# Moving typed projections and relation rows of 42 tiles into the first attention's pass

## The chip, the cores and the metric

The kernel runs on one core of a Trainium2 chip. The metric is the device time of one execution in microseconds. TensorE, VectorE, ScalarE, GpSimd and SyncE (SP) run their own programs and meet at semaphores.

## What is computed

The reference runs four graph layers over 6,250 nodes of 128 features and 100,000 edges, each with a residual and a norm: two convolutions with a linear layer, an attention of 8 heads, a second attention with types of nodes and edges, and a gated layer. The change touches what the third layer needs from the second one's output:

```python
def _decomp(x, nt, w_comp, w_basis):
    T = w_comp.shape[0]
    W = (w_comp @ w_basis).reshape(T, x.shape[-1], -1)
    h_all = jnp.einsum('ni,tio->tno', x, W)
    return h_all[nt, jnp.arange(x.shape[0])]
...
k = _decomp(node_feat, node_type, w_comp_k, w_basis_k).reshape(n, H, DK)
q = _decomp(node_feat, node_type, w_comp_q, w_basis_q).reshape(n, H, DK)
v = _decomp(node_feat, node_type, w_comp_v, w_basis_v).reshape(n, H, DK)
kt = jnp.einsum('nhi,thij->tnhj', k, relation_att)[edge_type, src]
```

The values are treated as the keys are, with `relation_msg`. So every node gets a typed key, query and value (a sum over four basis products, weighted by its type's coefficients), and keys and values are multiplied by eight relation matrices.

## The kernel before

**Tiles.** The nodes are 49 tiles of 128 (`NT`); the edges, sorted by their target, are 832 chunks of 128, taken in 104 *halves* of 8 chunks. Eight halves are a *window* (13 in all); softmax maxima are scanned window by window. The stages follow each other with a barrier between them (`new_stage`): sort, first convolution, second convolution, first attention (`attention_pass("gat", ...)`), typed projections (lines 2315 to 2499), second attention (`attention_pass("hgt", ...)`), nodes, gated layer, output.

**The first attention's pass** (lines 1708 to 2292, four programs written out by hand). For half n:
- GpSimd (`gathers`, line 757) issues 8 indirect DMAs, 128 rows each, into one of four row buffers, once the half four before it is scored and spilled.
- VectorE (`half`, line 2227) makes the one-hot of the table (2203), multiplies the messages of half n - 12 by their exponentials (2129), adds the sums of half n - 13 (805, two additions), then waits for the gathered rows of half n and scores them (2209 to 2217). In the first halves of a window it scans maxima (2143 to 2180).
- TensorE (`half`, line 2011) looks up the table for half n (1975), then weighs half n - 12 in two parts (`weigh`: clearing, 793, and products, 796). At a window's first half it transposes keys and scores (1960, 1962), at the fourth it transposes back.
- ScalarE (`half`, line 1910) makes the edge one-hots of half n - 12 (1875, 1878) and its denominators (1882), waits until the rows of half n have landed, and issues their spill to memory (1929). At a window's first half it copies scores and keys first; at the fourth it makes the exponentials first (1900).
- SP loads rows for the one-hots (1822) twelve halves ahead and reloads spilled rows (1829).

`LAG` is 12: when the gathers are over, twelve halves remain to be weighed. That is the tail.

**Node steps.** `ThirdNodes` (lines 1573 to 1706) finishes one node tile per two halves, from half 24 on, for 45 of the 49 tiles; the last four are finished together behind the tail. An even half (b = 0) has VectorE's step (1635 to 1664: divide, add, normalize, for three different tiles) and TensorE's transpose (1701), which waits for VectorE's step of that half; an odd half (b = 1) has a copy and a square root on ScalarE (1683, 1685) and TensorE's product with a weight (1705). The tile that an even half's VectorE step completes lies in `x_cur`. Each engine's node step stands at the end of its half: on ScalarE behind the spill's issue, on TensorE behind the second `weigh`.

**The stage behind** (lines 2315 to 2499) takes all 49 tiles, in seven groups of seven, software-pipelined. For a tile: ScalarE copies the features (2450); TensorE transposes them (2401); ScalarE copies them down (2456); TensorE makes three products of 512 columns for k, v, q, each in its own PSUM bank (2408); ScalarE scales the first 128 columns of each (2471); VectorE adds the other three, nine sums in all (2379), its copies of coefficients (2367) ahead; TensorE transposes k and v (2416), ScalarE copies them (2462); TensorE makes eight products of 256 columns out of 32 rows each, one row group after another, into four banks (2426); ScalarE copies the four banks to a staging buffer (2479); SP stores it as 1 MB (2353). GpSimd has one operation (2360). `q_tab`, the queries, stays in SBUF for the second attention.

The weights, coefficients and relation blocks for that stage are loaded and prepared in the first window of the first attention's pass (`weights`, `type_tables`, `priorities`).

## Time and profile before

| | |
|---|---|
| median of 3 runs | 7558.73 us (7551.57 to 7559.55) |
| the profiled execution's own time | 7554.35 us |
| its span, first to last instruction | 7552.5 us |
| mean granted TensorE clock | 0.775 of full speed |
| TensorE busy | 4910.9 us (65%) |
| VectorE busy | 4682.7 us (62%) |
| ScalarE busy | 3188.4 us (42%) |
| GpSimd busy | 4883.0 us (65%) |
| bytes moved by DMA | 925.24 MB |

Times below are microseconds from the span's start. The engines are PE (TensorE; PEld its weight loads), DVE (VectorE), ACT (ScalarE), POOL (GpSimd) and SP; a q behind the name means the engine's sequencer. An f32 product is two matmul instructions in the trace. A group of the timeline holds several instructions that stand together, with the time from the start of its first to the end of its last. The busy share of one engine says little by itself in a kernel of stages; each stage has its own limit.

### The profile page before, as it was taken

The page shows a single profiled execution, that of the slowest core. Times are in us where ns is not written, and L with a number is a line of the kernel's source. Part 1 is how long each engine was busy: PE and PEld are TensorE (multiplying, and loading weights), DVE is VectorE, ACT ScalarE, POOL GpSimd, SP SyncE. Part 2 cuts the span into 40 slices and gives each one's busy share as a digit, 9 for nine tenths or more (in the row PEclk, how much of TensorE's full clock was granted, in tenths as well). Part 3 has the DMA queues.
Part 4 walks back from the last instruction along what each step waited for, and adds up shares of the span by engine and source line. Part 5 has one row for each costly group of instructions (what it writes and reads, how often), then busy time and mean ns, then how long its engine had stood idle before and what let it go on. Part 6 is the DMA issues. An engine that isn't in the chain of part 4 may idle for free. (4 is left out here: it accounts for less than half of the span.)

```text
span 7552.5 us, 95692 instructions
## 1 busy us (share of the span) xinstructions
PE 4910.9 (65%) x26906; PEld 3728.8 (49%) x26906; DVE 4682.7 (62%) x12437; ACT 3188.4 (42%) x7393; POOL 4883.0 (65%) x4968
## 2 busy tenths in 40 slices
PE   8999801666676777774365655856656666777774
PEld 6777601444444455553254544435555543555553
DVE  8999801555554577775456666645666566566666
ACT  0222200444443444442244444746665642555553
POOL 0677775777776777774777773047777700777774
PEclk9776655888887888886566666967887787899997
DMA  1333201222223222223666665567777822766665
GB/s 29 79 82 79 58 2 28 52 55 55 56 55 48 53 56 55 56 55 56 168 180 183 183 183 118 195 196 230 231 230 224 221 69 82 217 209 210 209 208 146
DMA packets 817681, 925.24 MB, mean 123 GB/s; under 512 B 120147, under 2 KB 656219, under 8 KB 816923
## 3 DMA queue, kind: packets, MB, share of 16 engines
q0 software_dynamic: 198144, 441.54, 23.4%
q1 hardware_dynamic: 395118, 365.43, 16.2%
q10 hardware_dynamic: 223916, 112.15, 5.1%
q8 instruction: 245, 4.01, 0.2%
q14 instruction: 258, 2.11, 0.1%
HBM read 724.85 MB, written 193.87 MB: 122 GB/s over the span
## 5 line engine op out<-in xcount | busy, mean ns | idle before, releaser
L757 POOL DMA_INDIRECT arena<-t,d_src x2496 | 2441.0, 978 | 902.6 <-issue 759.2
L796 PE MATMUL ps<-arena 128*128 128x128 f32 (+2 forms) x8320 | 1779.4, 374 | 755.9 <-DMA arena<-t,d_src 623.5
L796 PEld LDWEIGHTS ps<-arena 128*128 128x128 f32 x8320 | 1567.2, 255 | 1015.7 <-issue 921.6
L805 DVE TENSOR_TENSOR arena<-arena,ps 128x512 f32 (+2 forms) x1040 | 835.4, 803 | 710.4 <-PE ps L796 656.9
L757 POOL DMA_INDIRECT arena<-t,d_typed x832 | 817.2, 982 | 488.8 <-issue 252.7
L721 POOL DMA_INDIRECT d_rec<-arena x784 | 789.0, 1006 | 442.7 <-issue 251.9
L2750 POOL DMA_INDIRECT arena<-t,s_dst x832 | 795.5, 956 | 295.6 <-issue 250.7
L793 PE MATMUL ps<-int_tmp 128*128 128x512 bf16 (+1 forms) x1664 | 554.7, 402 | 475.0 <-DVE arena L805 238.9
L1234 PE MATMUL ps<-arena 128*128 128x416 f16 x3328 | 770.4, 385 | 0.0
L1975 PE MATMUL ps<-arena 128*128 x2496 | 408.5, 296 | 451.7 <-ACT arena L1870 294.2
L1173 ACT ACTIVATE arena<-arena 128x128 f16<-128x128 f16 x1664 | 662.6, 480 | 6.9
L1975 PEld LDWEIGHTS ps<-arena 128*128 128x128 f32 (+1 forms) x2496 | 352.4, 204 | 518.9 <-issue 493.3
L1875 ACT ACTIVATE arena<-iota_row,d_lw 128x128 f32<-128x128 f32 x1664 | 506.5, 387 | 211.6 <-DMA arena<-t,d_src 167.6
L1193 DVE TENSOR_SCALAR arena<-iota_row,d_lw 128x128 f32<-128x128 f32 x1664 | 473.2, 360 | 79.4 <-DVE x_cur L1425 31.9
L1234 PEld LDWEIGHTS ps<-arena 128*128 128x128 f16 x3328 | 334.8, 114 | 249.7 <-issue 103.0
L1168 ACT ACTIVATE arena<-iota_row,arena 128x128 f16<-128x128 f32 x832 | 264.5, 391 | 426.3 <-PE ps L1236 409.5
L793 PEld LDWEIGHTS ps<-int_tmp 128*128 128x128 bf16 x1664 | 154.4, 110 | 581.6 <-DVE arena L805 308.8
L2779 ACT ACTIVATE arena<-iota_row,s_lo 128x128 f32<-128x128 f32 x832 | 254.4, 388 | 430.3 <-PE ps L796 430.3
L2836 DVE TENSOR_TENSOR ps<-ps,arena 128x512 f32<-128x512 f32 x208 | 145.3, 699 | 423.8 <-DMA arena<-t,s_dst 369.8
L2222 DVE TENSOR_TENSOR arena<-ps,arena 128x512 f32<-128x512 f32 x208 | 135.2, 687 | 404.0 <-DMA arena<-t,d_typed 357.6
L1202 DVE TENSOR_SCALAR arena<-arena 128x832 f16<-128x832 f16 x832 | 316.8, 442 | 0.0
L683 PEld LDWEIGHTS ps<-arena 128*128 128x128 f32 x1568 | 258.8, 254 | 53.1 <-issue 45.3
(451 smaller groups left out, 8054.2 us busy)
## 6 DMA issues: line engine op xcount, KB each, us to landing
spill<-arena ACTq DMA_DIRECT2D x208, 512.0 KB, 4.2
arena<-spill SPq DMA_DIRECT2D x208, 512.0 KB, 5.1
arena<-d_loT SPq DMA_DIRECT2D x208, 256.0 KB, 5.0
arena<-s_loT SPq DMA_DIRECT2D x104, 512.0 KB, 4.9
arena<-key_d SPq DMA_DIRECT2D x98, 512.0 KB
t<-arena SPq DMA_DIRECT2D x49, 1024.0 KB, 4.4
arena<-t,d_src POOLq DMA_INDIRECT x2496
arena<-t,d_typed POOLq DMA_INDIRECT x832
```

Of the source, the lines that this page charges most:

```text
L721: pool.indirect_dma_start(out=d_rec[:, :], out_offset=bass.IndirectOffsetOnAxis(ap=row[:, c:c + 1], axis=0), in_=d_recs[:, c, :], in_offse ...
L757: pool.indirect_dma_start(out=rows[r][:, i, :], out_offset=None, in_=table, in_offset=bass.IndirectOffsetOnAxis(ap=idx[:, 8 * n + i:8 * n ...
L793: nc.tensor.matmul(half[:, :, 0:self.width], zeros16[:, 0:P], self.blank, start=True, stop=False, skip_group_check=True)
L796: return nc.tensor.matmul(self.banks[i // 4][:, bass.ds(self.slot[i], self.width)], weights, rows, start=False, stop=False, skip_group_che ...
L805: nc.vector.tensor_tensor(at, at, got, ALU.add).then_inc(self.added, 1)
L1173: last = nc.scalar.activation(at_r[:, b, a, j], far[:, b, j], ACT.Relu, bias=places[:, 2 + 2 * a, at_c + j:at_c + j + 1], scale=places[:, ...
L1193: one_hot = nc.vector.tensor_scalar(at[:, s, :], iota_row[:, :], lw[:, 8 * n + i, 0:1], lw[:, 8 * n + i, 1:2], ALU.is_equal, ALU.mult)
L1202: nc.vector.tensor_scalar(at_q[:, b, j], iota_q, places[:, 0, at_c + j:at_c + j + 1], None, ALU.is_equal)
L1234: nc.tensor.matmul(place_bank(a, z), at_r[:, b, a, j], at_q[:, b, j, z * Q_W:(z + 1) * Q_W], start=False, stop=False, skip_group_check=True)
L1875: last = nc.scalar.activation(at[:, b, i], iota_row[:, :], ACT.Abs, bias=lw[:, 8 * n + i, 0:1], scale=-1.0)
L1975: last = nc.tensor.matmul(looked_up(b, z)[:, (i - 4 * z) * tab_w:(i - 4 * z + 1) * tab_w], hot_T[:, b, i * P:(i + 1) * P], source[:, bass. ...
L2750: pool.indirect_dma_start(out=rows[:, 8 * b + i, :], out_offset=None, in_=t4, in_offset=bass.IndirectOffsetOnAxis(ap=s_dst[:, 8 * n + i:8 ...
```

## The change

The nodes' class gets, for the tiles 0 to 41 (`MADE = NT - GT = 42`), the work of the stage behind. Tile u = m - 2 gets its typed projections, and tile v = m - 3 its relation rows, where m is the node step's number. In an even half TensorE makes the relation rows of tile v in five pieces and transposes the features of tile u; in an odd half it makes the four products of tile u and transposes k and v. All of it uses one buffer of 512 PSUM columns (`FULL`, the place of the looked-up table) and one of 256 (`UPPER`). TensorE's node step begins with a wait for the half's scores, and ends with one for the last copy (even half) or the last sum (odd half), since the next look-up writes `FULL`. ScalarE's node step is split: `scalar_between` stands behind the denominators, `scalar` behind the spill's issue. The queries are kept in the accumulators' columns and copied to `q_tab` in the stage behind, which keeps seven tiles, written out, without the copies of features and coefficients. SP gets a store a tile, behind a reload.

```diff
+            FULL, UPPER = ps[:, 0:512], ps[:, 768:1024]
+            PIECES = ((0, None), (1, 0), (2, None), (1, 1), (3, None))
...
+            def features(self, pe, u):
+                need(pe, self.rows_down, len(self.PIECES) * u - 1)
+                nc.tensor.transpose(self.UPPER[:, 0:P], of_tiles(x_cur, u), ident[:, :]).then_inc(self.x_up, 1)
+
+            def keys_up(self, pe, u):
...
+                pe.wait_ge(self.x_down, u + 1)
+                nc.tensor.matmul(self.FULL, self.xT, basis["k"], start=True, stop=True).then_inc(self.parts_up, 1)
+
+            def values_up(self, pe, u):
+                nc.tensor.matmul(self.UPPER, self.xT, basis["v"][:, 0:256], start=True, stop=True).then_inc(self.parts_up, 1)
+                pe.wait_ge(self.summed, SUMS * u + 4)
+                nc.tensor.matmul(self.UPPER, self.xT, basis["v"][:, 256:512], start=True, stop=True).then_inc(self.parts_up, 1)
+                nc.tensor.matmul(self.FULL, self.xT, basis["q"], start=True, stop=True).then_inc(self.parts_up, 1)
+
+            def raise_kv(self, pe, u):
+                pe.wait_ge(self.summed, SUMS * u + 6)
+                for m in range(2):
+                    last = nc.tensor.transpose(self.UPPER[:, m * P:(m + 1) * P], (self.k, self.v)[m], ident[:, :])
+                last.then_inc(self.kv_up, 1)
+
+            def relation(self, pe, u, i):
...
+                if i == 0:
+                    pe.wait_ge(self.kv_down, u + 1)
+                if i >= 2:
+                    pe.wait_ge(self.rows_down, len(self.PIECES) * u + i - 1)
+                g, a = self.PIECES[i]
+                of_g = slice(32 * g, 32 * g + 32)
+                for j, n in enumerate(("att", "msg")):
+                    if a is None or a == j:
+                        out_ap = self.FULL[:, 256 * j:256 * j + 256] if a is None else self.UPPER
+                        last = nc.tensor.matmul(out_ap, self.kv_T[of_g, j], rel[n][of_g, :], start=True, stop=True)
+                last.then_inc(self.rows_up, 1)
...
+            def bases(self, act, u):
...
+                for m in range(3):
+                    act.wait_ge(self.parts_up, 4 * u + (1, 2, 4)[m])
+                    nc.scalar.activation(self.kvq(u, m), self.part_of(m, 0), ACT.Copy, scale=coefficient(u, m, 0)).then_inc(self.based, 1)
...
+            def lower_rows(self, act, u):
+                need(act, self.stored[u % 2], 16 * (u // 2))
+                st = self.st[u % 2].rearrange("p (t a g f) -> p a t g f", t=TN, a=2, g=GROUPS_OF)
+                for i, (g, a) in enumerate(self.PIECES):
+                    act.wait_ge(self.rows_up, len(self.PIECES) * u + i + 1)
...
+            def sum_parts(self, dve, u):
+                for m in range(3):
+                    dve.wait_ge(self.based, 3 * u + m + 1)
+                    for q in range(1, NB):
+                        if m == 1 and q == 2:
+                            dve.wait_ge(self.parts_up, 4 * u + 3)
+                        if q > 1:
+                            dve.wait_ge(self.summed, SUMS * u + (NB - 1) * m + q - 1)
+                        nc.vector.scalar_tensor_tensor(self.kvq(u, m), self.part_of(m, q), coefficient(u, m, q), self.kvq(u, m), ALU.mult, ALU.add).then_inc(self.summed, 1)
+
+            def store(self, sp, u):
+                sp.wait_ge(self.rows_down, len(self.PIECES) * (u + 1))
+                number, = numbers(sp, u, 1)
+                sp.dma_start(t3_rows[bass.ds(P * number, P), :, :], self.st[u % 2].rearrange("p (t f) -> p t f", f=2 * D)).then_inc(self.stored[u % 2], 16)
+
+            def sync(self, sp, n):
+
+                for u in range(MADE):
+                    if n == (2 * u + 20 if u < MADE - 5 else min(2 * u + 23, HALVES - 1)):
+                        self.store(sp, u)
...
+            def scalar_between(self, act, m, b):
+                if b == 0 and 0 <= m - 3 < MADE:
+                    self.lower_kv(act, m - 3)
+                if b == 1:
+                    if 0 <= m - 2 < MADE:
+                        self.features_down(act, m - 2)
+                    self.scalar_step(act, m, [(h, t, 1) for h, t in ((3, m - 1), (1, m)) if underway(t)])
+
             def vector(self, dve, m, b):
+                if b == 1 and 0 <= m - 2 < MADE:
+                    self.sum_parts(dve, m - 2)
                 if b == 0:
+                    if 0 <= m - 3 < MADE:
+                        dve.wait_ge(self.kv_down, m - 2)
...
             def scalar(self, act, m, b):
-                if b == 1:
-                    self.scalar_step(act, m, [(h, t, 1) for h, t in ((3, m - 1), (1, m)) if underway(t)])
+                if b == 0 and 0 <= m - 3 < MADE:
+                    self.lower_rows(act, m - 3)
+                if b == 1 and 0 <= m - 2 < MADE:
+                    self.bases(act, m - 2)
...
+            def tensor(self, pe, m, b, n):
+                u, v = m - 2, m - 3
+                typed, related = 0 <= u < MADE, 0 <= v < MADE
+                if typed or related:
+                    pe.wait_ge(self.scored, 2 * n + 2)
+                if b == 0:
+                    if related:
+                        self.relation(pe, v, 0)
+                    if underway(m):
+                        self.tensor_step(pe, m, b, 1)
+                    if related:
+                        for i in range(1, len(self.PIECES)):
+                            self.relation(pe, v, i)
+                    if typed:
+                        self.features(pe, u)
+                    if related:
+                        pe.wait_ge(self.rows_down, len(self.PIECES) * (v + 1))
+                else:
+                    if typed:
+                        self.keys_up(pe, u)
+                    if underway(m):
+                        self.tensor_step(pe, m, b, 1)
+                    if typed:
+                        self.values_up(pe, u)
+                        self.raise_kv(pe, u)
+                        pe.wait_ge(self.summed, SUMS * (u + 1))
...
                         if live(lv):
                             edge_hots(WH * lv + lj, b)
                             denominators(lv, lj, b)
+                        if nodes:
+                            node_step(nodes.scalar_between, act, w, j)
...
+                for i, number in enumerate(numbers(sp, MADE, GT)):
+                    sp.wait_ge(kv_out, GROUPS_OF * (i + 1))
+                    sp.dma_start(t3_rows[bass.ds(P * number, P), :, :], kv_st(i)).then_inc(kv_dma[i], 16)
...
+                made = of_tiles(acc_att, 0, MADE, D + H).rearrange("p (t f) -> p t f", f=D + H)[:, :, 0:D]
+                nc.vector.tensor_copy(tiled(of_tiles(q_tab, 0, MADE)), made).then_inc(q_kept, 1)
```

## Rows read from the trace of the kernel before

**Rows 1.** Windows: us, each engine's busy us (x instructions), TensorE's granted clock, DMA share, GB/s.

```profile
3700.00:4600.00 900.00, 533.82 (x2789) 443.69 (x2789) 559.78 (x1529) 395.03 (x1044) 686.47 (x702) 0.66 0.67 182
4620.00:4733.00 113.00, 57.01 (x320) 48.77 (x320) 74.16 (x205) 57.09 (x156) 0.69 (x2) 0.70 0.35 74
4733.00:4975.00 242.00, 207.50 (x1225) 103.66 (x1225) 149.61 (x490) 176.27 (x489) 7.92 (x1) 0.97 0.62 213
2600.00:2800.00 200.00, 150.54 (x841) 109.02 (x842) 152.35 (x535) 97.76 (x294) 152.47 (x157) 0.83 0.21 55
5200.00:5600.00 400.00, 243.31 (x1499) 219.45 (x1497) 249.43 (x430) 243.91 (x497) 305.50 (x311) 0.80 0.78 230
```

**Rows 2.** Source line 757 in the first attention's pass: duration min/median/max, first and last start.

```profile
L757 POOL DMA_INDIRECT arena<-t,d_src x832: 944/945/1823, 3549.3 to 4619.4; - x167
```

**Rows 3.** Waits of the pass and its tail: us in all, times, longest.

```profile
DVE arena L2209 <- DMA arena<-t,d_src: 302.2, 83, 10.1
```

**Rows 4.** Timeline of the tail.

```profile
4673.70 0.33 PE L1701 MATMUL ps<-ident,w_sb 128*128 128x128 f32 x1 [1.87 <-DVEq L1628]
...
4690.07 0.40 PE L793 MATMUL ps<-int_tmp 128*128 128x272 bf16 x2
...
4691.46 1.09 PE L796 MATMUL ps<-arena 128*128 128x136 f32 x8
...
4694.83 1.29 DVE L2129 TENSOR_TENSOR arena<-arena 128x512 f32<-128x512 f32 x2 [0.74 <-DMA arena<-spill]
...
4694.83 2.44 ACT L1875 ACTIVATE arena<-iota_row,d_lw 128x128 f32<-128x128 f32 x8
...
4696.04 0.71 DVE L805 TENSOR_TENSOR arena<-arena,ps 128x544 f32 x1
...
4696.81 0.63 PE L793 MATMUL ps<-int_tmp 128*128 128x272 bf16 x2 [2.28 <-DVE arena L805]
...
4697.30 1.15 ACT L1878 ACTIVATE arena<-arena,ones 128x1024 f32<-128x1024 f32 x1
...
4698.35 0.24 ACT L1882 ACTIVATE arena<-arena 128x64 f32<-128x64 f32 x1
...
4699.50 2.02 PE L796 MATMUL ps<-arena 128*128 128x136 f32 x8
...
4702.32 0.16 DVE L1658 RECIPROCAL arena<-arena 128x1 f32<-128x1 f32 x1
...
4705.71 0.33 PE L1701 MATMUL ps<-ident,w_sb 128*128 128x128 f32 x1 [1.08 <-DVEq L1628]
```

**Rows 5.** Source lines of the stage behind: durations, first and last start; the store's landing.

```profile
L2479 ACT ACTIVATE arena<-ps x196: 592/602/619, 4743.2 to 4969.4; 128x512 f32<-128x512 f32 x196
...
L2379 DVE SCALAR_TENSOR_TENSOR arena<-ps,arena x441: 340/351/353, 4736.7 to 4964.9; 128x128 f32<-128x128 f32 x147
...
L2471 ACT ACTIVATE arena<-ps,arena x147: 367/394/416, 4736.2 to 4962.3; 128x128 f32<-128x128 f32 x147
...
DMA to landing us min/median/max: 4.4/4.4/6.2
```

**Rows 6.** Timeline of the stage behind, one tile: start, us, engine, line.

```profile
4852.24 2.74 PE L2408 MATMUL ps<-arena 128*128 128x512 f32 x6
...
4855.02 1.15 PE L2426 MATMUL ps<-arena 32*128 32x256 f32 x16
```

**Rows 7.** Lines of the pass: busy us, mean ns | idle before.

```profile
L2203 DVE TENSOR_SCALAR arena<-arena,iota_part 128x1024 bf16<-128x1024 bf16 x92 | 45.6, 496 | 9.4 <-DVE x_cur L1642 8.7 <-DVE arena L2191 0.2
```

**Rows 8.** Timeline of the tail's first halves, a window's own steps.

```profile
4642.23 1.11 PE L1960 MATMUL ps<-ident,arena 128*128 128x128 f32 x4 [3.38 <-ACT arena L1892]
...
4661.09 1.28 DVE L2177 TENSOR_TENSOR_SCAN arena<-arena,before 128x512 f32<-128x512 f32 x1
...
4663.07 1.28 ACT L1900 ACT_TABLE_LOAD   x1
...
4664.36 0.63 ACT L1900 ACTIVATE arena<-arena 128x512 f32<-128x512 f32 x1
```

More of the change, by code:

```diff
@@ new lines, in sync_tail @@
+            def sync_tail(self, sp):
+                for i in range(2):
+                    sp.wait_ge(self.stored[i], 16 * MADE // 2)
+            def scalar_between(self, act, m, b):
[5 more added lines that the diff above has]
+                    self.scalar_step(act, m, [(h, t, 1) for h, t in ((3, m - 1), (1, m)) if underway(t)])
@@ L2381, in first @@
-                def first(k):
-                    coefficients(k, 0)
-                    coefficients(k, 1)
-                    sums_of(k, 0)
-                def turn(k, more):
-                    for i in range(GT):
-                        if more or i + 2 < GT:
-                            coefficients(*tile_at(k, i + 2))
-                        if more or i + 1 < GT:
-                            sums_of(*tile_at(k, i + 1))
-                ahead(dve, first, turn)
+                            nc.vector.scalar_tensor_tensor(out_ap, ps[:, o_ps:o_ps + D], coefficient(MADE + i, m, q), kvq[:, i, m], ALU.mult, ALU.add).then_inc(summed, 1)
@@ L2403, in typed, with features @@
-                def typed(k, i):
-                    n = GT * k + i
-                    pe.wait_ge(xt_sb, n + 1)
+                def features(i):
+                    need(pe, kv_sb, i - 1)
+                    need(pe, xt_sb, i)
+                    nc.tensor.transpose(features_ps, of_tiles(x_cur, MADE + i), ident[:, :]).then_inc(xt_ps, 1)
+                def typed(i):
+                    pe.wait_ge(xt_sb, i + 1)
                     for m, name in enumerate("kvq"):
-                        need(pe, summed, SUMS * (n - 1) + 3 * m + 3)
+                        need(pe, summed, SUMS * (i - 1) + 3 * m + 3)
@@ L2428, in rows @@
                                 last.then_inc(kv_ps, 1)
-                def first(k):
-                    features(k, 0)
-                    features(k, 1)
-                    typed(k, 0)
-                def turn(k, more):
-                    for i in range(GT):
-                        raise_kv(k, i, 1 if more or i + 1 < GT else 0)
-                        if more or i + 1 < GT:
-                            typed(*tile_at(k, i + 1))
-                        if more or i + 2 < GT:
-                            features(*tile_at(k, i + 2))
-                        rows(k, i)
@@ L2443, in _ @@
-                ahead(pe, first, turn)
+                features(0)
+                features(1)
+                typed(0)
+                for i in range(GT):
+                    raise_kv(i)
+                    if i + 1 < GT:
+                        typed(i + 1)
+                    if i + 2 < GT:
+                        features(i + 2)
+                    rows(i)
             @block.scalar
             def _(act):
-                def features(k, i):
-                    n = GT * k + i
-                    need(act, xt_ps, n - GT + 1)
-                    nc.scalar.activation(x_new[:, i * D:(i + 1) * D], x_cur[:, bass.ds(D * n, D)], ACT.Copy).then_inc(x_rdy, 1)
@@ L2489, in turn @@
-                def turn(k, more):
-                    for i in range(GT):
-                        lower_kv(k, i)
-                        if more or i + 1 < GT:
-                            typed(*tile_at(k, i + 1))
-                        if more or i + 2 < GT:
-                            features_T(*tile_at(k, i + 2))
-                        rows(k, i)
-                        if more or i + 3 < GT:
-                            features(*tile_at(k, i + 3))
-                ahead(act, first, turn)
+                features_T(0)
@@ L2501, in build @@
+                features_T(1)
+                typed(0)
+                for i in range(GT):
+                    lower_kv(i)
+                    if i + 1 < GT:
+                        typed(i + 1)
+                    if i + 2 < GT:
+                        features_T(i + 2)
+                    rows(i)
         attention_pass("hgt", d_typed, t3, 2 * D, D, q_tab, D, False)
```

182 lines of the change are left out of this document (92 added, 90 removed).

## The prediction, made blind

> **What bounds the kernel now.** I read the windows of the stages first, then the gathers, the waits, and single halves of the timeline. The change touches two stages: the pass of the first attention, with its tail, and the stage behind it. The stage behind it takes 242 us, TensorE busy for 207 of them at the full clock [rows 1]; nothing is gathered there. The pass is GpSimd's: 832 gathers start between 3549.3 and 4619.4 us [rows 2], so a half (8 gathers) costs 1070.1 / 104 = 10.3 us. No engine holds it up: VectorE stands 302 us in 83 waits until gathered rows land [rows 3], 3.6 us each. Behind the last gather comes a tail of 113 us (12 halves that lag), in which nothing is gathered and the chain of engines sets the pace. The node step's transposes start at 4673.70 and, three steps of two halves later, at 4705.71 [rows 4]: 10.7 us for two halves, 5.3 a half.
>
> **What the change removes.** The stage's copies of rows, four a tile, run from 4743.2 to 4969.4 for 49 tiles [rows 5]. Less the last tile's own 1.5 us that is 224.7 / 48 = 4.68 us a tile; 42 tiles go: 42 x 4.68 = 196 us. Filling (10 us until the first row copy) and the last store (4.4 us [rows 5]) stay. The new copy of 42 q tiles, 5,376 columns, lies on VectorE behind its last sums, beside ScalarE's last row copies and the store; I count it as nothing, 6 us if that cover fails.
>
> **What it adds, and the loop that it closes.** Per tile and two halves of the pass: on TensorE one transpose, four products of 256 or 512 columns and two transposes in the odd half, and five pieces (eight products of 256 columns) in the even one; on ScalarE 1 + 3 + 1 + 5 activations; on VectorE 9 sums; on SP one 1 MB store. It is not their busy time that counts but their order. In the new ScalarE program the row copies (even half) and the bases (odd half) stand behind the half's edge one-hots and ahead of the next half's. They wait for TensorE's node section, which stands behind the half's two weighings, and these wait for the edge one-hots of the same half. So one-hots, weighing and node section come strictly one after another, half by half; up to now ScalarE's node step waited for nothing of its own half on TensorE but that one transpose. The loop, at the high and the low clock of TensorE:
> - One-hots and denominators: from 4694.83 to the end of the 1.15 us Relu that starts at 4697.30, plus 0.24: 3.7 us [rows 4].
> - Weighing: 4690.07 to 4692.55 = 2.5 us at the high clock, 4696.81 to 4701.52 = 4.7 us at the low one [rows 4].
> - Even section: the pieces share one 512-column buffer, so full piece, copy, full piece, copy, full piece, copy. A product of 512 f32 columns takes 2.74 / 3 = 0.91 us [rows 6] at a clock of 0.97 to 1, about 1.7 at the low one; a copy 0.60 [rows 5]; two handoffs 0.2. Three times 1.71 is 5.1 us, or three times 2.5 and 0.6 for the transpose and half piece squeezed between, 8.1.
> - Odd section: keys 0.9, base 0.4, three sums 1.06 (0.35 each [rows 5]), one sum of the values 0.35, the second half of the values 0.46, q 0.91, base 0.4, three sums 1.06, handoffs 0.5: 6.1 us; 8.0 at the low clock, where each product is longer.
>
> The row-group matter is weighed here. In the old stage eight products of 256 columns, the four row groups one behind the other, take 1.15 us together [rows 6]; one after another at 0.91 per 512 columns they would be 3.6. The new pieces take both products of one group, then hand over. I therefore take 3.6 in the sum above and not 1.15. The Trainium skill (TensorEngine Tiling (Array Packing), Key Properties) says that different row tiles execute in parallel, with which the 1.15 us agrees, and that a change of the tiling mode drains TensorE; the new order changes it several times a tile, and no row here prices that. With parallel pieces the three full ones would cost 0.3 us each and the even section 3.3 instead of 5.1.
>
> Even half, from the moment that TensorE leaves the odd section: ScalarE has left it 1.1 us earlier, with the last base, so its one-hots are ready at 2.6. VectorE needs 0.5 (one-hot of the table, 0.496 [rows 7]), 1.3 for the messages and 0.7 for the first addition: 2.8. Weighing ends at 5.3 (7.5 at the low clock). Meanwhile VectorE adds, scores (to 4.6) and does its node step of 3.4 us (4702.32 to 4705.71 in the tail [rows 4]), so the transpose of the even section can't start before 8.0; only the first full piece can. From there transpose 0.3, half piece 0.5, two full pieces and copies: 12.1. At the low clock the section starts at 7.5 and ends at 15.6. Odd half: 3.7 + 0.1 + 2.5 + 6.1 = 12.4, low clock 3.8 + 4.7 + 8.0 = 16.5. The look-up lies beside the one-hots in both.
> A window of eight halves adds: at its first half eight transposes (four in 1.11 us [rows 8]) and a copy of 512 columns (0.60 [rows 5]) ahead of the one-hots, 3 us; at the third VectorE's scans and carries (each scan 1.28 [rows 8]), 4; at the fourth the table load and the exponential ahead of the one-hots, 1.28 + 0.63 [rows 8] + 0.4 = 2.3; at the fifth the rescaling, 1.3; 11 in all with small change, 2.75 a tile.
> Two halves then take 24.5 + 2.75 = 27.2 us at the high clock and 34.9 at the low. The granted clock is 0.66 in this pass, where TensorE is busy for 59% of the time, 0.83 at 75%, 0.80 at 61% and 0.97 at 86% [rows 1]. The loop above keeps it busy for some 60 to 70%, so I take 0.8, and nearer to the high end than to the low: 29.5 us, 14.75 a half against 10.3.
>
> **The sum.** Node work begins at half 28, the new one at 29: 74 halves x (14.75 - 10.3) = +329. In the tail nine halves carry it, without look-up and scores' windows: 26.8 / 2 = 13.4 against 5.3, +73. The stage behind: -196. The gathers' ring lets GpSimd run four halves ahead, which shortens nothing once the loop is slower. SP: each store stands behind a reload and ahead of the one-hot rows of the half after next but one; its wait ends with TensorE's even section, and the next load is wanted over a half later: nothing. Together +206: the profiled execution's 7554.35 us become 7760; the median of the runs shown is 4.4 above it, so 7765.
>
> **The rivals.**
> - *GpSimd stays the bound* (the other side). Place: the two halves of a tile; price: none in the pass as long as they take less than 20.6 us, with the four buffers to smooth windows. For it: VectorE's 3.6 us of waiting a half, and busy shares of 44% (ScalarE) to 62% (VectorE) that leave room for all the added instructions. Against it: the one-hots, weighings and sections in series, 22.5 us even with every wait for VectorE left out (7.4 + 5.0 + 11.2 - 1.1). The time: -196 and some +50 in the tail: 7410. The point from which the change as a whole pays is a loop of (196 - 73) / 37 + 20.6 = 23.9 us. A version in which I overrate handoffs and sections, and the loop takes 22.5 to 24, gives 7500 to 7600.
> - *The low clock.* The loop has a pause of 2.6 to 3.7 us in each half, in which TensorE does only the look-up; if it falls to the low clock as often as in the pass now, all terms go to the low end: 74 x 7.15 + 9 x 10.8 - 196 = +430, 7985.
> - *The stores collide.* 42 stores of 1 MB join a pass whose DMA engines are busy 67% at 182 GB/s [rows 1]. The reloads of spilled rows have one half to land. If each store's 4.4 us [rows 5] fell on the chain, +185 on the forecast: 7950. Against it: a slower loop moves the same bytes in more time, and the second attention shows 230 GB/s. The Trainium skill (DMA: Bandwidth & Descriptors, SWDGE vs HWDGE vs iDMA) says that an engine takes its software and hardware queues in turn, so gathers would share with the stores; that is this rival's mechanism, and no row here shows such a queue switch.
>
> **How the numbers follow.** Forecast case (the loop, mixed clock) 0.66; low clock 0.12; stores on the chain 0.05; a loop near the break-even 0.09, of which 0.05 ends below, 0.03 level and 0.01 above; GpSimd still the bound 0.08. All terms at the high clock give 74 x 3.3 + 9 x 7 - 196 = +111, 7670; the range goes 50 lower for handoffs that are taken too long, and up to 7930, short of the low clock's 7985. A measurement of this kernel can tell about 0.2%, 15 us. Faster by more 0.13, within 0.03, slower 0.84.
>
> **What would show it.** Right: gathers with idle time that a score ends, some 14 to 15 us a half from half 29 on; ScalarE's one-hots (line 1875 before) that wait for nothing but its own row copies, and TensorE's first clearing of a half waiting for ScalarE; a tail of 170 to 200 us; a stage behind of 45 to 50 us; a clock near 0.8 in the pass. Wrong: gathers still at 10.3 us a half; waits for stores or reloads in the pass; even sections well under 5 us.

## The result, and the profile after

The changed kernel takes 7918.01 us in the median of 4 runs (7917.37 to 7920.96), the kernel before 7557.26 (7551.57 to 7559.55, 4 runs on the same chip): a ratio of 1.0485, 95% interval 1.0472 to 1.0497. The forecast was slower, and its range of 7620 to 7930 holds the time, near its end; its centre, 7765, is 153 us short. What follows is about those 153 us, and about whether the work could be placed where it costs nothing.

The gathers' line in the profile after, as in [rows 2]: first the 832 of the first attention, then the line of the whole program, whose second row is the second attention. The columns are duration in ns (min/median/max), then first and last start in us.

```profile
L757 POOL DMA_INDIRECT arena<-t,d_src x832: 942/945/1800, 3544.2 to 5067.3; - x167
...
L757 POOL DMA_INDIRECT arena<-t,d_typed x832: 949/953/1950, 5342.4 to 6411.8; - x167
```

The second attention's gathers take the same 1069 us as before, but begin at 5342.4; in the kernel before that row reads:

```profile
L757 POOL DMA_INDIRECT arena<-t,d_typed x832: 949/953/1823, 4976.4 to 6045.9; - x167
```

So 366.0 us are lost by then, and no more behind. The pass's gathers stretch from 1070.1 to 1523.1 us. The row copies of the stage behind (now line 2592, 28 of them; 196 in [rows 5]) say what came back:

```profile
L2592 ACT ACTIVATE arena<-ps x28: 591/600/617, 5308.2 to 5335.5; 128x512 f32<-128x512 f32 x28
```

From the first to the last of them it is 27.3 us instead of 226.2: 198.9 back, 196 forecast. From the pass's first gather to the first row copy it is 1764.0 instead of 1193.9: 570.1 lost, 402 forecast. The stage's term held; the whole miss lies in the pass and its tail.

Windows of the pass, of the tail and of the stage behind (columns as in [rows 1]):

```profile
3900.00:5000.00 1100.00, 709.02 (x2937) 505.83 (x2937) 523.97 (x1478) 418.93 (x1108) 512.05 (x524) 0.66 0.50 141
5067.00:5287.00 220.00, 136.61 (x570) 99.47 (x569) 99.37 (x269) 89.60 (x241) 0.95 (x1) 0.69 0.28 80
5300.00:5340.00 40.00, 29.74 (x173) 14.40 (x171) 23.78 (x64) 24.15 (x61) 6.44 (x1) 0.93 0.53 182
```

No engine is full: TensorE is busy 64% of the pass, GpSimd 47% (76% before), and the DMA share fell from 0.67 to 0.50. That is how a series of short steps looks. The waits of 3900 to 5000 us (us in all, times, longest):

```profile
POOL arena L757 <- DMA spill<-arena: 395.3, 55, 11.0
ACT arena L1695 <- PE ps L1671: 303.1, 96, 8.9
DVE arena L1708 <- ACT arena L1683: 243.1, 64, 10.9
ACT arena L1683 <- PE ps L1644: 213.4, 32, 8.2
PE ps L793 <- issue: 195.1, 53, 6.0
```

GpSimd waits for buffers of the ring to come free (first row). ScalarE waits for TensorE's pieces (L1671) and keys (L1644), VectorE for ScalarE's bases (L1683), and TensorE, at the clearing that opens a weighing (L793), for "issue", that is for nothing that another engine did. The last row was not in the forecast.

One tile in the timeline, first its odd half, then its even one (start, duration, engine, line, idle before and what ended it):

```profile
4533.64 2.43 ACT L2035 ACTIVATE arena<-iota_row,d_lw 128x128 f32<-128x128 f32 x8
4534.66 1.15 PE L2140 MATMUL ps<-arena 128*128 x8 [1.14 <-ACT arena L1695]
4537.16 0.24 ACT L2042 ACTIVATE arena<-arena 128x64 f32<-128x64 f32 x1
4538.98 0.61 PE L793 MATMUL ps<-int_tmp 128*128 128x272 bf16 x2 [3.17 <-issue]
4539.39 2.02 PE L796 MATMUL ps<-arena 128*128 128x136 f32 x8
4543.47 1.22 PE L1644 MATMUL ps<-arena 128*128 128x512 f32 x2
...
4548.42 2.43 ACT L2035 ACTIVATE arena<-iota_row,d_lw 128x128 f32<-128x128 f32 x8
4551.19 0.71 DVE L805 TENSOR_TENSOR arena<-arena,ps 128x544 f32 x1
4551.94 0.24 ACT L2042 ACTIVATE arena<-arena 128x64 f32<-128x64 f32 x1
4553.88 0.61 PE L793 MATMUL ps<-int_tmp 128*128 128x272 bf16 x2 [2.11 <-issue]
4554.29 2.02 PE L796 MATMUL ps<-arena 128*128 128x136 f32 x8
4558.05 1.13 PE L1671 MATMUL ps<-arena 32*128 32x256 f32 x4
4563.84 0.60 ACT L1695 ACTIVATE arena<-ps 128x512 f32<-128x512 f32 x1 [1.89 <-PE ps L1671]
4564.34 1.85 ACT L2035 ACTIVATE arena<-iota_row,d_lw 128x128 f32<-128x128 f32 x6
```

This is the loop that the forecast described: one-hots, weighing, section, and the next half's one-hots at the section's end, 14.78 + 15.92 = 30.7 us for a tile. Between the last denominator (4537.40, 4552.18) and the clearing lie 1.58 and 1.70 us in which neither ScalarE nor TensorE works for the half. There TensorE's own queue loads the half's eight slot numbers into registers:

```profile
L160 PEldq TENSOR_LOAD <-d_tile x129: 587/1022/2362, 3906.2 to 4998.3; - x129
```

These rows mix two kinds of load that take turns. The look-up's takes 0.59 us each time (64 of them, 0.60 at most); the weighing's, also of eight numbers, takes 1.0 to 2.4 us, 1.6 in the mean of 65. The two of the tile above fill the two pauses:

```profile
L160 PEldq TENSOR_LOAD <-d_tile x1: 1385/1385/1385, 4537.5 to 4537.5; - x1
...
L160 PEldq TENSOR_LOAD <-d_tile x1: 1502/1502/1502, 4552.3 to 4552.3; - x1
```

The weighing's load stands behind the waits for one-hots and denominators, where nothing covers it. From 3900 to 5000 us the clearing opens 1.94 us behind the denominators in the mean of the odd halves and 1.70 in the even ones.

### The profile page after: what moved, and what is told of

Same layout as the page of the kernel before. It is cut to its first block and busy times, and to the rows that moved or that the text cites. A ratio compares the mean times of both kernels' runs of the same rounds, so it can differ in the third digit from the quotient of the medians.

```text
span 7916.1 us, 95607 instructions
## 1 busy us (share of the span) xinstructions
PE 5163.6 (65%) x26990; PEld 3899.4 (49%) x26990; DVE 4685.2 (59%) x12389; ACT 3195.4 (40%) x7386; POOL 4877.5 (62%) x4968
## 5 line engine op out<-in xcount | busy, mean ns | idle before, releaser
L796 PE MATMUL ps<-arena 128*128 128x128 f32 (+2 forms) x8320 | 1809.4, 379 | 748.5 <-DMA arena<-t,d_src 618.0
L796 PEld LDWEIGHTS ps<-arena 128*128 128x128 f32 x8320 | 1596.8, 259 | 1010.7 <-issue 914.4
L793 PE MATMUL ps<-int_tmp 128*128 128x512 bf16 (+1 forms) x1664 | 559.7, 405 | 645.2 <-issue 266.8
L793 PEld LDWEIGHTS ps<-int_tmp 128*128 128x128 bf16 x1664 | 154.6, 110 | 754.7 <-issue 401.9
L1708 DVE SCALAR_TENSOR_TENSOR arena<-ps,arena 128x128 f32<-128x128 f32 x378 | 128.8, 350 | 383.5 <-ACT arena L1683 342.8
```

Of the source, the lines that this page charges most:

```text
L793: nc.tensor.matmul(half[:, :, 0:self.width], zeros16[:, 0:P], self.blank, start=True, stop=False, skip_group_check=True)
L796: return nc.tensor.matmul(self.banks[i // 4][:, bass.ds(self.slot[i], self.width)], weights, rows, start=False, stop=False, skip_group_che ...
```

## The experiments

Each is measured against the kernel before, on the same chip and in the same session, which gives its ratio, and edits the changed kernel. Gains in microseconds are differences from medians of other sessions (from 7918 where nothing else is said). The kernel before had medians of 7554.42 to 7572.73 in these sessions, so a gain or loss in microseconds is good to some 15 us.

**1. The weighing's register loads ahead of its waits.**

```diff
                         if s == 0:
+                            if nodes:
+                                sums.slots(pe, n)
                             pe.wait_ge(hot, n + 1)
                             pe.wait_ge(den, n + 1)
-                            sums.slots(pe, n)
+                            if not nodes:
+                                sums.slots(pe, n)
```

> Edit: in the first attention's weighing, TensorE loads the eight slot numbers ahead of its waits for one-hots and denominators instead of behind them. Theory (one-hots, weighing and node section in series, and two register loads of TensorE's queue inside that series that the prediction left out): in an odd half the clearing comes 1.4 us earlier, in an even half the wait for VectorE's node step hides most of it (0.4 kept); 1.8 us a tile over 37 tiles in the pass and some in the tail: 7918 becomes 7845. Rival (the forecast missed its size by TensorE's low clock alone, the loads lie beside other work): within 10 us of 7918.

7814.43 (two runs, 7803.20 and 7825.65; ratio 1.0336, 1.0299 to 1.0372): 104 us back, 73 expected. The low clock alone (the rival) would have left the time at 7918. In the even halves the clearing now opens right behind ScalarE's copy:

```profile
L160 PEldq TENSOR_LOAD <-d_tile x142: 587/592/2770, 3906.8 to 4994.5; - x142
...
PEld ps L793 <- ACT arena L2038: 109.2, 47, 4.8
PE ps L793 <- ACT arena L2042: 73.6, 36, 2.9
```

The first row's median fell, but it mixes the two kinds of load. In the even halves the weighing's load now takes 0.6 us and ends by the time the denominators do: the clearing opens 0.24 us behind them, 1.70 before. In the odd halves it got longer, 2.4 us in the mean, and still outlasts them: there the clearing opens 0.72 us behind, 1.94 before. One such load starts at 4512.5, where the denominators end at 4514.30 and the clearing starts at 4515.39:

```profile
L160 PEldq TENSOR_LOAD <-d_tile x1: 2686/2686/2686, 4512.5 to 4512.5; - x1
```

That is 1.46 and 1.22 us less, 2.7 a tile and 113 us over 42 tiles, which agrees with the 104 within the spread of the runs. The expectation had the larger part in the odd half. Why the same load takes 0.6 us in one place and 1.4 to 2.7 in another is open. About two thirds of the missed 153 us hang on where one register load stands in a queue.

**2. ScalarE's one-hots made a half ahead**, before the section's copies instead of behind them.

```diff
                         if live(lv):
-                            edge_hots(WH * lv + lj, b)
+                            if not nodes:
+                                edge_hots(WH * lv + lj, b)
                             denominators(lv, lj, b)
...
                         if nodes:
+                            if n + 1 >= LAG:
+                                edge_hots(n + 1 - LAG, 1 - b)
                             node_step(nodes.scalar, act, w, j)
```

> Edit: ScalarE makes the edge one-hots of the next half ahead of its own node step (row copies or bases) instead of behind it; the buffer of the one-hots is double, so nothing else changes. Theory (series): an odd half starts weighing 2.5 us earlier, an even half 0.4, and a window's exponentials and key copies are no longer ahead of the one-hots, 5 us a window: 4.3 us a tile, 160 us in the pass and 20 in the tail: 7740. Rival (the bound is elsewhere: VectorE's own sequence, or gathers and spills): less than 30 us gained.

7760.12 (1.0264, 1.0234 to 1.0294): 158 us back (178 expected), 1.9 us a half over 83 halves. The series is real: taking one member out shortens it, with not one instruction less. That it gives 1.9 and not the one-hots' whole 3.6 (4548.42 to 4552.04 in the tile above) agrees with what now comes last: the register load, which this kernel still has behind its waits (2.02 us ahead of the first row here), and in some even halves the node step of VectorE, for which TensorE's transpose (L1855) waits:

```profile
4403.48 0.61 PE L793 MATMUL ps<-int_tmp 128*128 128x272 bf16 x2 [1.50 <-issue]
...
4426.49 0.47 PE L1855 MATMUL ps<-ident,w_sb 128*128 128x128 f32 x1 [3.38 <-DVEq L1757]
```

**3. Both, and the next half's tile numbers loaded early as well** (short diff: experiments 1 and 2, and `load_next(n)` ahead of the last wait of TensorE's section).

> Edit: both edits before at once (one-hots of the next half ahead of ScalarE's node step, slot numbers loaded ahead of the waits), and the tile numbers of the next look-up loaded ahead of the node section's last wait. Series theory: 7918 less 158 (one-hots) less about 70 (the slots' gain shares the odd half's pause with the one-hots, but once the one-hots are early the load is all that is left of it) less 0.6 us in each of 76 halves = 7650. Rival (the two gains are the same pause, so they don't add; VectorE's node step sets the even half): 7720 to 7760.

7723.09 (1.0198, 1.0181 to 1.0215). The two do not add up (104 + 158 = 262, measured 195): they shorten the same pause, as the rival said.

**4. Every store twice**, to a second table.

```diff
                 sp.dma_start(t3_rows[...], self.st[u % 2]...).then_inc(self.stored[u % 2], 16)
+                sp.dma_start(t3_twin[...], self.st[u % 2]...).then_inc(self.stored[u % 2], 16)
```

> Edit: each of the 42 relation row tiles is stored twice, the second time to a table that nobody reads (1 MB more every two halves). Series theory: the stores lie beside the loop: 7918 to 7933. Rival (stores collide with gathers, spills and reloads, and that is where the time over the forecast went): each costs up to its own 4.4 to 4.7 us again, 8070 to 8110.

7942.48 (1.0505): 24 us more in the medians and 15 by the ratios, for 42 more stores of 1 MB: 0.4 to 0.6 each, 9 us above the 7933 expected and far below the rival's 8070. (The intervals of the two ratios, 1.0474 to 1.0535 here, overlap, so it may also be nothing.) The DMA share rises to 0.58 and the traffic to 173 GB/s in the same window:

```profile
3900.00:5000.00 1100.00, 709.02 (x2954) 506.23 (x2953) 520.76 (x1471) 415.39 (x1100) 516.41 (x529) 0.68 0.58 173
```

So the collision rival falls. (A second store costs that little; that the first does too is inferred, since no kernel without the stores was run.)

**5. Six zero products ahead of each look-up**, in TensorE's pause, to keep it at work.

```diff
+                                if z == 0 and n >= 30:
+                                    for i in range(6):
+                                        nc.tensor.matmul(ps[:, 192:192 + 320].rearrange("p (r f) -> p r f", r=4), zeros16[:, 0:P], bcast_mid(zeros16[:, 0:80], 4), start=True, stop=True)
```

> Edit: six added products of zeros, 320 columns in bf16, ahead of each look-up from half 30 on, in the pause in which TensorE waits for the one-hots; their results are written over by nobody's reader. Theory that the low clock in the pass (0.66 granted against the 0.8 of the forecast) is the other half of the missed size: the granted clock of the pass rises to 0.75 or more, weighing and sections shorten by more than the up to 1.6 us that the products take: 7800 to 7880. Rival (the clock doesn't follow, or the products only lengthen the loop): clock 0.66 to 0.7, 7918 to 8020.

7934.44 (1.0494). TensorE's busy time in the window rose from 709.02 to 753.96 us, its clock from 0.66 only to 0.68:

```profile
3900.00:5000.00 1100.00, 753.96 (x3330) 527.57 (x3329) 522.12 (x1473) 416.10 (x1100) 520.32 (x531) 0.68 0.49 142
...
L2139 PE MATMUL ps<-int_tmp x384: 296/471/474, 3908.4 to 4986.6; 128*128 128x320 bf16 x192
```

Even that rise can't be put down to the products: experiment 4's kernel, with TensorE's work unchanged at 709.02 us, shows 0.68 in the same window as well. The rival's range (7918 to 8020, clock 0.66 to 0.7) holds. A little more work in the pause doesn't buy the high clock here. What the low clock costs in all is not measured by this.

**6. The section cut in three**, a part ahead of each weighing and one behind, so that round trips between the engines lie beside weighings (keys or the first row piece; values or the second; the rest).

```diff
+                            slots_first(WH * lv + lj)
+                        if nodes:
+                            node_step(nodes.tensor, pe, w, j, n, 0)
+                        if live(lv):
                             weigh(WH * lv + lj, b, 0)
...
+                        if nodes:
+                            node_step(nodes.tensor, pe, w, j, n, 1)
                         if live(lv):
                             weigh(WH * lv + lj, b, 1)
...
-                            node_step(nodes.tensor, pe, w, j, n)
+                            node_step(nodes.tensor, pe, w, j, n, 2)
```

> Edit: TensorE's node section is cut in three and laid around the two weighings (keys or the first piece ahead of the first weighing, values or the second piece between them, the rest behind), ScalarE's lowering of features or keys and values comes ahead of its one-hots, register loads come ahead of waits. So ScalarE's copies and VectorE's sums run while TensorE weighs. Series theory: what was in series and is now beside the weighing is the one-hots (the keys' base waits for them instead), three sums and two copies: 5 to 6 us a tile beyond the previous kernel's gain, a loop of 23 to 25 us against the 20.6 that GpSimd needs: 7530 to 7600, about level with the kernel before, and gathers with little idle time. Rival (a section cut up pays in handoffs what it gains, TensorE's own time at the low clock is the bound): 7650 to 7750.

7861.94 (1.0379, 1.0362 to 1.0396). Both expectations missed, the nearer one by over 100 us. With the tile numbers' early load that this kernel has as well, it is slower than experiment 1's. In its timeline the first part waits for the look-up's score and the slot numbers, and runs at the low clock (2.05 us for the keys' product, 1.22 in the tile above); the weighing stands behind it. The load of the slot numbers, now ahead of this first part, runs from 4515.7 for 2.34 us, and over the window the 33 loads ahead of the keys take 2.2 us in the mean:

```profile
4516.94 1.15 ACT L2047 ACTIVATE arena<-arena,ones 128x1024 f32<-128x1024 f32 x1
4518.25 2.05 PE L1644 MATMUL ps<-arena 128*128 128x512 f32 x2 [2.36 <-issue]
4520.09 0.66 PE L793 MATMUL ps<-int_tmp 128*128 128x272 bf16 x2
...
4531.89 2.07 PE L1673 MATMUL ps<-arena 32*128 32x256 f32 x4 [2.32 <-DVE arena L2424]
```

The window 3900 to 5000 shows TensorE busier (805.84 us) at a lower clock, 0.62.

**7. The same with the one-hots a half ahead** (the edits of 2 and 6).

> The node section cut in three around the weighings, and ScalarE's one-hots made a half ahead. Theory (the cut version lost its gain because its first piece waits for the score and its bases stand behind the one-hots on ScalarE): moving the one-hots away gives back 1.5 to 2 us a half as it did in the uncut kernel, 125 to 165 us, so 7700 to 7740 from 7862. Rival (the cut version is held by the round trips of its own shared banks, PE to ScalarE to VectorE to PE, and by the lower clock): under 60 us, 7800 or above.

7818.90 (1.0349, 1.0332 to 1.0366): 43 us back; in the uncut kernel the same move gave 158, and 91 where the loads were early (7814 to 7723, the tile numbers' load early as well). The gain and the time fit the rival of this run: under 60 us, 7800 or above. Which of its parts holds the cut version is not shown: TensorE is busy for 822.22 us of 1100 at a clock of 0.63, its parts wait on trips through two shared buffers, and the slot numbers' load stands ahead of the first part. Why the clock is lower, busier as TensorE is, stays open.

**8 and 9. 28 tiles in the pass and 21 in the stage behind it**, in the changed kernel and in that of experiment 3.

```diff
-        MADE = NT - GT
+        MADE = 28
```

> The changed kernel with 28 tiles made in the pass and 21 left in the stage behind it (42 and 7 before). Theory (each half with a tile's work costs the same, 17.1 us against 10.3 without, in the tail 14.6 against 5.3, and a tile left in the stage behind costs 4.68 there): 19 halves of the pass lose 6.8 us each, the tail's 9 halves lose 9.3 each, 14 tiles come back at 4.68: -129 - 84 + 66 = -147, so 7771; the stage behind takes 44 + 66 = 110 us. Rival (the low clock is the bigger part, and the pass stays at it to its end because the gathers' own work holds it there): the freed halves lose under 4 us each, -75 - 84 + 66 = -93, 7825.

> One-hots ahead and register loads early together, with 28 tiles made in the pass and 21 in the stage behind it. Theory: that kernel's half is 17.1 - 195/83 = 14.75 us, so 19 freed halves give back 19 x 4.45 = 85 us, the tail's nine about 67, and the stage behind takes 66 more: -86, from 7723 to 7637. For the kernel before to be beaten the halves would have to come to under 12.6 us, so it stays ahead by about 75. Rival (the freed halves let the clock rise in the other ones too): 7590 or below.

7781.63 (1.0298, 1.0281 to 1.0316) and 7633.11 (1.0105, 1.0088 to 1.0122): 136 and 90 us back, 147 and 86 expected; both theories are nearer than their rivals. Each half with a tile's work has its price, whatever the others do. 28 tiles in the pass of experiment 3's kernel leave 7633 - 7554 = 79 us of loss, 2.8 a tile on the average. The 14 tiles taken out gave 90 us, over 6 each; the tail's cost most (from the last gather to the first row copy 200.1 us in experiment 3's kernel, 123.8 here).

**10. One tile per four halves instead of one per two**: 18 in the pass, 31 behind it, with the two moves of experiment 3.

```diff
+        def typed_at(m):
+            return (m - 2) // 2 if 0 <= m - 2 < 2 * MADE and m % 2 == 0 else -1
+
+        def related_at(m):
+            return typed_at(m - 1)
```

> The two moves together (one-hots ahead, register loads early), 18 tiles made in the pass, one per four halves instead of one per two, and 31 left in the stage behind it. Theory (a half's time is the larger of TensorE's series and the gathers' 10.3 us, and the rings let a long half borrow from a short one): two halves of some 14 us, one with the features' transpose alone of 9 and one without work of 8 are 45 us against 4 x 10.3 = 41, so a tile costs the pass about 4 us and saves 4.68: 18 x -0.7 = -12, about 7540, level with the kernel before or just ahead of it. Rival (no borrowing: the gathers' buffers and the spills hold every free half at 10.3): a tile costs the same 2.8 us net as it does with one tile per two halves (28 tiles: +79), so +50, 7605.

7545.07 (9 runs, 7537.15 to 7557.45) against 7562.42: 0.9976, interval 0.9966 to 0.9986, near the 7540 of the theory. The loss is gone. This kernel has fewer tiles than experiment 9's as well as a wider spacing; what a tile costs at either spacing is worked out under experiment 11. Its gathers:

```profile
L757 POOL DMA_INDIRECT arena<-t,d_src x832: 943/947/1902, 3545.9 to 4701.8; - x167
```

**11. The same with 2 tiles in the pass and 47 behind it** (SP also loads the tile numbers of the stage behind one by one).

> As the kernel with 18 tiles in the pass and 31 in the stage behind it, with 2 and 47 instead. Theory (the moved tiles themselves bring the gain, 18 x -0.7 and a little more): 16 tiles go back at 0.7 to 1.1 us each, so 7556 to 7563 from 7545, level with the kernel before. Rival (the gain comes from the stage behind, whose turns are written out and whose copies of features and coefficients are gone, or from the two moves, and a tile in the pass costs what it saves): 7545 or below.

7543.88 (11 runs) against 7558.69: 0.9979, 0.9970 to 0.9988. The rival's time is right, and so is its sentence that a tile in the pass costs what it saves. First the gathers of the pass, then the row copies of the stage behind, of this kernel:

```profile
L757 POOL DMA_INDIRECT arena<-t,d_src x832: 942/945/1717, 3547.3 to 4624.5; - x167
...
L2618 ACT ACTIVATE arena<-ps x188: 592/600/619, 4749.3 to 4959.0; 128x512 f32<-128x512 f32 x188
```

and the row copies of experiment 10's kernel:

```profile
L2617 ACT ACTIVATE arena<-ps x124: 591/600/618, 4823.4 to 4960.1; 128x512 f32<-128x512 f32 x124
```

The first row copy comes 1202.0 us after the first gather here and 1277.5 in experiment 10: 75.5 us for 16 more tiles, 4.7 each. What a tile saves behind is (209.7 - 136.7) / 16 = 4.6. So a well spaced tile costs just what it brings. The same two rows of experiment 9's kernel, one tile per two halves with the same two moves, tell what the spacing does:

```profile
L757 POOL DMA_INDIRECT arena<-t,d_src x832: 942/945/1872, 3544.6 to 4832.7; - x167
...
L2611 ACT ACTIVATE arena<-ps x84: 592/602/618, 4956.5 to 5047.6; 128x512 f32<-128x512 f32 x84
```

There the first row copy comes 1411.9 us after the first gather, 209.9 more than with two tiles: 8.1 us for each of 26 more tiles, none of them in the tail. At one tile per four halves a long half borrows from a short one, and the price falls from 8.1 to 4.7.

Where the 15 us come from by which this kernel is faster than the one before is shown in part. Against the kernel before, the stage behind takes 209.7 instead of 226.2 us: it does two tiles less (9 us), and its turns, written out and without the copies of features and coefficients, take (209.7 - 1.5) / 46 = 4.53 us a tile against 4.68, 7 in all. But the two tiles cost the pass 8.1 (1202.0 against 1193.9), so the traces show 8.4 us of gain in the two stages together. The rest is a 2.0 us earlier start and scatter between runs, or not accounted for.

**12. Experiment 10 without the two moves.**

> 18 tiles in the pass, one per four halves, 31 behind it, without the two moves (one-hots and register loads where the change has them). Theory: a half with work is then 17.1 us, two of them with a lighter one of 11 and a free one of 9 to 10 make 54 against 45 with the moves; 17 tiles in the pass cost up to 9 us more each, 100 to 150 in all: 7645 to 7695. Rival (with room to borrow, the moves' 2.35 us a half lie in the rings' slack): within 30 of 7545.

7605.27 (1.0064, 1.0050 to 1.0078): 60 us more than experiment 10, between the two expectations (within 30 of 7545, and 7645 or above). Over 36 halves with work it is 1.7 each, somewhat less than the 2.35 (195 / 83) of the crowded pass, as it would be if a part of the moves' gain lay in the slack of the rings.

## Why the prediction was right, and where it was short

- **"The pass is GpSimd's", and the loop that replaces it.** Right. Gathers wait 395 us for the ring's buffers, and the timeline shows the series in the order forecast. That it is a series, experiment 2 shows.
- **The stage behind, -196.** Right: -198.9.
- **The stores, SP's queue.** Costed at nothing; a second set costs 15 to 24 us in all. What the first set costs was not measured.
- **The sections.** Slightly too long: from keys to the next one-hots 4.95 us (6.1 less the 1.1 of ScalarE's head start were forecast) and from the first piece to the next one-hots 6.29 (12.1 less 5.3) in the tile above. The rows of two products of one row group (1.13 us at 4558.05) are near the 0.91 taken for 512 columns, and not near the 0.3 of parallel pieces: the choice of 3.6 over 1.15 held. What a change of row groups costs is not told apart.
- **The step that failed, one: weighing stands right behind the denominators** ("3.7 + 0.1 + 2.5 + 6.1"). It left out a step that TensorE's queue has in both kernels, the register load of `weigh`. In the kernel before, the gathers set the pass, so the load lay in time that TensorE had to spare; once the loop closed, the clearing came 1.58 and 1.70 us behind the denominators instead of 0.1 and 0.2, 3.0 a tile, and 3.3 by the window's means (1.94 and 1.70). Nothing else held it there: the one addition of VectorE that this clearing needs ended at 4551.90, ahead of the denominators. Issuing the load early took 2.7 a tile off (experiment 1), 113 us over 42 tiles by the trace and 104 by the medians. The question that would have found it is what each queue issues between the wait and the first product. The Trainium skill (DMA: Bandwidth & Descriptors, Latency and other measured facts) gives a tensor_load a floor of about 600 ns; the shortest load on TensorE's queue, 587 ns, agrees, while VectorE's loads of two numbers and SP's of one are below it in the same window of the changed kernel:

```profile
L160 DVEq TENSOR_LOAD <-d_tile x72: 520/534/775, 3910.3 to 4989.8; - x72
L160 SPq TENSOR_LOAD <-s_tile x32: 270/274/292, 3918.7 to 4974.3; - x32
```

- **The step that failed, two: "so I take 0.8".** The granted clock in the pass is 0.66, as before, with TensorE busy 64%. The forecast read four windows as if busy share set the clock; here TensorE has about the same share as at 5200 to 5600 in [rows 1] (61% and 0.80), and the lower clock. Why is open; experiment 5 did not move it. The weighings of the tile above open at the low clock, 2.02 us for a row of x8 (1.09 at the high one in [rows 4]). Against the 24.5 us of the high-clock loop the tile's 30.7 are +3.7 in weighings (8.7 instead of 5.0), +3.0 in loads, -0.5 in sections. At 0.8 the forecast had allowed 2.3 for the clock; the rest of that error is about 1 us a tile, 40 in all.
- **Windows.** From the keys of one tile at 4543.47 to those of the fourth tile after it at 4680.45, a window later, it is 137.0 us, 13.6 beyond four ordinary tiles (30.85 each), 11 forecast: 0.6 us a tile, 20 to 25 in all.
- **The tail.** The rate was forecast as 26.8 us a tile; the keys of its last tiles start 29.0 us apart (5203.39, 5232.10, 5261.42).
- **The sum.** 34.2 us a tile in the pass instead of 29.5 is 4.7 x 37 = 174 us; with the tail's 2.2 x 4.5 = 10 it is somewhat more than the 168 missed in pass and tail.
- **Where luck helped.** The range holds the time by 12 us. The measured loop of 34.2 us lies close to the low-clock rival's 34.9 and not to the forecast's 29.5, and the two errors above, loads and clock, both went one way. Had the sections not come out 0.5 us a tile shorter than forecast, some 20 us in all, the time would have been above 7930.
- **The rivals.** GpSimd staying the bound: no. No kernel with a tile per two halves was as fast as the kernel before (experiments 3 and 9 stay slower). The low clock: its loop was 34.9 us, the measured one 34.2, but by another way: of the 7 us beyond 27.2, about 3 are the loads. As a mechanism it was part of the answer. The stores: no, as far as a second set can tell.
- **What would show it.** The gathers' idle time was there, but a spill's landing ended most of it (395.3 us, against 36.8 for a score), at 17.1 us a half and not 14 to 15; the clock was 0.66 and not near 0.8. The tail (240.9 us from the last gather to the first row copy, 123.8 before; 170 to 200 forecast) was longer than forecast, in part, we infer, because GpSimd, running ahead in the ring, ends up to four halves earlier; "TensorE's first clearing of a half waiting for ScalarE" was wrong, it waited for "issue", and that was the first sign of the loads.

## What to carry to other kernels

Spare busy time on every engine isn't room: ask whether the added work closes a chain through one half or turn, and add up that chain with everything in it, register loads, waits and the clock that the rows show for this very stage. When work is moved under a pass that another engine bounds, space it so that a long turn can borrow from a short one, issue loads of registers ahead of the waits, and put whatever the next turn needs ahead of this turn's extra copies. Then price it against what it saves: here a tile per two halves cost 8.1 us, the well placed one 4.7, and either saved 4.6.

## What the runs showed of the hardware

- A TENSOR_LOAD of eight register values on TensorE's queue took 0.59 us each time for the look-up, and 1.0 to 2.4 us for the weighing (1.6 in the mean of 65), in the pass of the changed kernel. Issued ahead of the waits (experiment 1), the weighing's took 0.6 in the even halves and 2.4 in the odd ones. What decides between them is open.
- TensorE's granted clock did not follow its busy share once the order of work changed. In the window 3900 to 5000 it was 0.66 at 64% busy (changed kernel), 0.68 at 64% (experiment 4), 0.68 at 69% (experiment 5), 0.70 at 70% (experiment 1), 0.71 at 71% (experiment 2) and 0.72 at 74% (experiment 3), but 0.62 and 0.63 at 73 and 75% in the cut kernels (experiments 6 and 7). The stage behind had 0.93 at 74%. A low clock makes the same work fill more of the time (2.02 us against 1.09 for a row of x8), so the share is not a cause by itself. Which order of work keeps the clock high is not settled.
- 42 stores of 1 MB more, at a DMA share of 0.50 before them, cost 0.4 to 0.6 us each, if anything.
